# Sum of the two channel tiles from the fifth image to the last but one, with folded weights split straight from PSUM

## What was changed

- Images 3 and 4, (1, 0) and (1, 1), and the last one, (7, 1), stay raw; the sum of the tiles is made for the fifth to the fifteenth. Two images more are unrolled out of the loop.
- GpSimd's one-time work (differences of the projection weights, sums and differences of the band, sum of w2) is cut into pieces and put in other places, most of them later.
- w2's high part is made by VectorE directly from PSUM (before: VectorE made w2_raw, GpSimd w2_hi); its low part is read from PSUM by one operation with two ALU steps. GpSimd rebuilds w2_raw as high plus low for the summed weights.
- VectorE makes phi's low part ahead of the second half's theta_low, and o_in's first low part ahead of the second pooling of g.
- In the last two images some orders change: the second half's shift rows come ahead of the subtraction, the last image takes output tile 0 ahead of tile 1, and VectorE copies it out (`out_of_psum`) without the subtraction.

The diff without its first part, which only renames semaphores:

```diff
--- before.py
+++ after.py
...
@@ -240,6 +242,10 @@
 
             return upto(per_image, i, par, within) - 2 * per_image
 
+        def from_fifth(per_image, i, par, within):
+
+            return upto(per_image, i, par, within) - 4 * per_image
+
         def following(i, par):
             return (i, 1) if par == 0 else (i + 1, 0)
 
@@ -250,7 +256,9 @@
 
             image(0, 0)
             image(0, 1)
-            with engine.Fori(1, PAIRS - 2) as i:
+            image(1, 0)
+            image(1, 1)
+            with engine.Fori(2, PAIRS - 2) as i:
                 image(i, 0)
                 image(i, 1)
             for i in (PAIRS - 2, PAIRS - 1):
@@ -266,11 +274,14 @@
         def has_next_but_one(i, par):
             return not (is_number(i) and i == PAIRS - 1)
 
-        def has_next_but_two(i, par):
-            return not is_number(i) or 2 * i + par + 3 < B
-
-        def is_raw(i):
-            return is_number(i) and i == 0
+        def has_summed_next_but_two(i, par):
+            return not is_number(i) or 2 * i + par + 3 < B - 1
+
+        def is_raw(i, par):
+            return is_number(i) and (i < 2 or (i, par) == (PAIRS - 1, 1))
+
+        def is_first_summed(i, par):
+            return is_number(i) and (i, par) == (2, 0)
 
         def is_last(i, par):
             return not has_next(i, par)
@@ -352,7 +363,7 @@
             def x_edges(i, par):
                 for h in range(2):
                     sp.wait_ge(x_lo_ready[h], from_second(1, i, par, 1))
-                tiles = slice(0, CT if is_raw(i) else 1)
+                tiles = slice(0, CT if is_raw(i, par) else 1)
                 high, low = x_hi[:, par, tiles], x_lo[:, par, tiles]
                 stack_edges(x_edge[:, par, tiles], x_edge_loaded[par], (high, high, low))
 
@@ -393,7 +404,7 @@
                 if has_next(i, par):
                     x_edges(*following(i, par))
                 else:
-                    for h, f in ((0, 1), (0, 0), (1, 0)):
+                    for h, f in ((0, 0), (0, 1), (1, 0)):
                         cols = slice(h * HALF, (h + 1) * HALF)
                         sp.wait_ge(out_evacuated[h][f], upto(1, i, par, 1))
                         sp.dma_start(out_v[2 * i + par][:, f, cols], y[:, par, f, cols]).then_inc(y_stored[par], 16)
@@ -476,35 +487,45 @@
                 pool.wait_ge(g_w_loaded, 16)
                 nc.gpsimd.tensor_tensor(proj_d[:], proj_raw[:, 1], proj_raw[:, 0], ALU.subtract).then_inc(proj_d_ready, 1)
 
-            def projection_difference_parts():
+            def thetaphi_difference_parts():
                 pool.wait_ge(proj_d_ready, 1)
-                pool.wait_ge(phi0_copied[0], 1)
-                nc.gpsimd.tensor_copy(tp_dw[:, 0:2], tp_d).then_inc(proj_dw_hi_ready, 1)
-                nc.gpsimd.tensor_copy(g_hi_dw[:], g_d).then_inc(proj_dw_hi_ready, 1)
-                pool.wait_ge(proj_dw_hi_ready, 2)
-                nc.gpsimd.tensor_tensor(tp_dw[:, 2:4], tp_d, tp_dw[:, 0:2].bitcast(F32), ALU.subtract).then_inc(proj_dw_ready, 1)
-                nc.gpsimd.tensor_tensor(g_lo_dw[:], g_d, g_hi_dw[:].bitcast(F32), ALU.subtract).then_inc(proj_dw_ready, 1)
-
-            def w2_high():
+                nc.gpsimd.tensor_copy(tp_dw[:, 0:2], tp_d).then_inc(tp_dw_hi_ready, 1)
+                pool.wait_ge(tp_dw_hi_ready, 1)
+                nc.gpsimd.tensor_tensor(tp_dw[:, 2:4], tp_d, tp_dw[:, 0:2].bitcast(F32), ALU.subtract).then_inc(tp_dw_ready, 1)
+
+            def g_difference_parts():
+                pool.wait_ge(proj_d_ready, 1)
+                nc.gpsimd.tensor_copy(g_hi_dw[:], g_d).then_inc(g_dw_hi_ready, 1)
+                pool.wait_ge(g_dw_hi_ready, 1)
+                nc.gpsimd.tensor_tensor(g_lo_dw[:], g_d, g_hi_dw[:].bitcast(F32), ALU.subtract).then_inc(g_dw_ready, 1)
+
+            def w2_sum():
+
+                pool.wait_ge(w2_ready, 1)
+                nc.gpsimd.tensor_tensor(w2_raw[:], w2_hi[:].bitcast(F32), w2_lo[:].bitcast(F32), ALU.add).then_inc(w2_raw_ready, 1)
                 pool.wait_ge(w2_raw_ready, 1)
-                nc.gpsimd.tensor_copy(w2_hi[:], w2_raw[:]).then_inc(w2_hi_ready, 1)
-
-            def w2_sum():
-
                 nc.gpsimd.tensor_tensor(w2_s[:], w2_raw[:, 0:P], w2_raw[:, P:C], ALU.add).then_inc(w2_s_ready, 1)
+
+            def w2_sum_high():
                 pool.wait_ge(w2_s_ready, 1)
                 nc.gpsimd.tensor_copy(w2_hi_s[:], w2_s[:]).then_inc(w2_s_hi_ready, 1)
+
+            def w2_sum_low():
                 pool.wait_ge(w2_s_hi_ready, 1)
                 nc.gpsimd.tensor_tensor(w2_lo_s[:], w2_s[:], w2_hi_s[:].bitcast(F32), ALU.subtract).then_inc(w2_s_lo_ready, 1)
 
-            def band_combined():
+            def band_sum():
 
                 nc.gpsimd.tensor_tensor(band_c[:, 0], band[:, 0, 0:P], band[:, 0, P:C], ALU.add).then_inc(band_c_ready, 1)
+
+            def band_difference():
                 nc.gpsimd.tensor_tensor(band_c[:, 1], band[:, 0, 0:P], band[:, 0, P:C], ALU.subtract).then_inc(band_c_ready, 1)
 
-            def band_combined_parts():
+            def band_combined_high():
                 pool.wait_ge(band_c_ready, 2)
                 nc.gpsimd.tensor_copy(band_hi_c[:], band_c[:]).then_inc(band_c_hi_ready, 1)
+
+            def band_combined_low():
                 pool.wait_ge(band_c_hi_ready, 1)
                 nc.gpsimd.tensor_tensor(band_lo_c[:], band_c[:], band_hi_c[:].bitcast(F32), ALU.subtract).then_inc(band_c_lo_ready, 1)
 
@@ -522,10 +543,8 @@
                                         ALU.subtract).then_inc(prob_lo_ready, 1)
 
             own_tiles()
-            projection_difference()
             x0_low(1, 1)
             phi0_copy(0)
-            projection_difference_parts()
             pool.wait_ge(phi0_lo_ready, 2)
             pool.wait_ge(phi0_copied[0], 1)
             pool.wait_ge(phi0_copied[1], 1)
@@ -536,16 +555,16 @@
             x_low(0, 1, 1)
             band_low()
             edge_weights()
-            w2_high()
+            band_sum()
             prob_low(0, 0, 0)
-            add_tiles(1, 0, 0)
-            w2_sum()
             prob_low(0, 0, 1)
             x_low(1, 0, 0)
-            add_tiles(1, 0, 1)
+            projection_difference()
+            thetaphi_difference_parts()
+            band_difference()
             x_low(1, 0, 1)
-            add_tiles(1, 1, 0)
-            band_combined()
+            w2_sum()
+            w2_sum_high()
 
             def image(i, par):
                 if is_first(i, par):
@@ -553,19 +572,22 @@
                 if has_next(i, par):
                     pool.wait_ge(theta_lo_ready, upto(2, *following(i, par), 1))
                     prob_low(i, par, 0)
-                    if is_second(i, par):
-                        add_tiles(1, 1, 1)
                     pool.wait_ge(theta_lo_ready, upto(2, *following(i, par), 2))
                     pool.wait_ge(phi_ready, from_second(1, *following(i, par), 1))
                     prob_low(i, par, 1)
                 for h in range(2):
                     if has_next_but_one(i, par):
                         x_low(i + 1, par, h)
-                    if is_second(i, par) and h == 0:
-                        band_combined_parts()
-                    if has_next_but_two(i, par):
+                    if has_summed_next_but_two(i, par):
                         ni, npar = following(i, par)
                         add_tiles(ni + 1, npar, h)
+                    if h == 0 and is_second(i, par):
+                        w2_sum_low()
+                        band_combined_high()
+                    elif h == 0 and is_number(i) and (i, par) == (1, 0):
+                        g_difference_parts()
+                    elif h == 0 and is_number(i) and (i, par) == (1, 1):
+                        band_combined_low()
 
             over_images(pool, image)
 
@@ -579,10 +601,11 @@
 
             def x_high(i, par, h):
                 cols = slice(h * HALF, (h + 1) * HALF)
-                if is_second(i, par):
-                    act.wait_ge(x_loaded[h][par], 16)
+                if is_raw(i, par):
+                    act.wait_ge(x_loaded[h][par], 16 * (i + par))
                 else:
-                    act.wait_ge(u_ready[h], from_third(1, i, par, 1))
+                    act.wait_ge(u_ready[h], from_fifth(1, i, par, 1))
+                if not is_second(i, par):
                     act.wait_ge(x_used[h], upto(2, i, par, -2))
                 nc.scalar.copy(x_hi[:, par, :, cols], x_raw[:, par, :, cols]).then_inc(x_hi_ready[h], 1)
 
@@ -988,14 +1011,15 @@
                 nc.vector.tensor_tensor(rows[:, tiles, :], row, own_rows(tiles),
                                         ALU.mult).then_inc(shift_rows_ready, 1)
 
-            def w2_whole():
+            def w2_high():
                 dve.wait_ge(w2_done, 1)
                 dve.wait_ge(gamma_loaded, 16)
-                nc.vector.tensor_scalar(w2_raw[:], w2_ps, gamma_sb[:, 0:1], None, ALU.mult).then_inc(w2_raw_ready, 1)
```

(60 more changed lines are left out.)

## The computation

```python
theta = jnp.einsum('bchw,kc->bkhw', x, theta_w).reshape(B, C // 8, HW).transpose(0, 2, 1)
phi = _pool2(jnp.einsum('bchw,kc->bkhw', x, phi_w)).reshape(B, C // 8, HW // 4)
beta = jax.nn.softmax(jnp.einsum('bnk,bkm->bnm', theta, phi), axis=-1)
g = _pool2(jnp.einsum('bchw,kc->bkhw', x, g_w)).reshape(B, C // 2, HW // 4)
o_in = jnp.einsum('bcm,bnm->bcn', g, beta).reshape(B, C // 2, H, W)
o = jnp.einsum('bchw,kc->bkhw', o_in, o_w)
x = gamma * o + x
# the filter: tpl is the 256 x 256 circular band made of the 27 taps
inhib = jnp.einsum('fc,bchw->bfhw', tpl, x)
return x + inhib
```

## Baseline

| quantity | value |
| --- | --- |
| device time, median of 3 runs | 278.09 us (277.76 to 279.19) |
| profiled execution: time, span | 277.84 us, 276.1 us |
| TensorE (PE) busy | 266.0 us (96%), 1196 matmuls |
| ScalarE (ACT) busy | 245.6 us (89%) |
| VectorE (DVE) busy | 244.3 us (88%) |
| GpSimd (POOL) busy | 191.3 us (69%) |
| chain that ended last | PE 84%, DVE 11%, DMA 2%, issue 1%, ACT 1% |
| granted TensorE clock | 0.999 |

### Profiler output for the unedited kernel

The page is one execution under the profiler, slowest core; times in us unless marked ns, Lnnn a source line. Parts: engine busy times, 40 slices in busy tenths (PEclk is TensorE's granted clock), DMA queues, the critical chain, the costliest instruction groups (busy, mean ns, idle before and its releaser), DMA issues.

```text
span 276.1 us, 4480 instructions
## 1 busy us (share of the span) xinstructions
PE 266.0 (96%) x1196; PEld 205.7 (74%) x1196; DVE 244.3 (88%) x442; ACT 245.6 (89%) x547; POOL 191.3 (69%) x120
## 2 busy tenths in 40 slices
PE   7797998999999999999999999999999999999993
PEld 3475776777877777887877788777778878777772
DVE  4999899898989989898998989899898989999853
ACT  4898997899998999999899999989999999998762
POOL 2798898958786786878678587867868786746000
PEclk9999999999999999999999999999999999999999
DMA  7978055163544515455452635546163644114034
GB/s 208 251 203 217 16 182 169 52 169 134 188 165 161 171 56 169 145 189 161 160 155 80 176 129 189 161 161 187 49 180 124 192 160 167 33 75 123 2 152 153
DMA packets 17382, 40.12 MB, mean 145 GB/s; under 512 B 2654, under 2 KB 3578, under 8 KB 17214
## 3 DMA queue, kind: packets, MB, share of 16 engines
q1 hardware_dynamic: 16682, 39.53, 45.7%
q10 hardware_dynamic: 688, 0.46, 0.5%
HBM read 17.45 MB, written 16.78 MB: 124 GB/s over the span
## 4 chain that ended last, share of the span: by engine, by line
PE 84%; DVE 11%; DMA 2%; issue 1%; ACT 1%; SPq 0%; DVEq 0%
PE psY L1123 9%; PE psY L1099 7%; PE psY L1100 7%; PE psY L1101 7%; PE psV L1258 6%; PE psY L1258 5%; PE psY L1241 5%; PE psV L1241 4%; PE psY L1264 3%; PE psX L1165 3%; PE psV L1264 3%; PE psZ L1165 3%; PE psY L1247 3%; PE psV L1101 3%; PE psV L1099 3%; PE psV L1100 3%
## 5 line engine op out<-in xcount | busy, mean ns | idle before, releaser
L521 POOL TENSOR_TENSOR prob_lo<-prob,prob_hi 128x1024 fp32r<-128x1024 f32 x30 | 72.1, 2403 | 40.6 <-DVE phi_aug L830 23.1
L470 POOL TENSOR_TENSOR x_lo<-x_raw,x_hi 128x1024 fp32r<-128x1024 f32 x30 | 72.0, 2399 | 17.2 <-ACT x_hi L587 16.7
L515 POOL TENSOR_TENSOR x_raw<-x_raw 128x512 f32<-128x512 f32 x28 | 36.6, 1308 | 0.0
L587 ACT CAST x_hi<-x_raw 128x1024 fp32r<-128x1024 f32 x30 | 31.8, 1060 | 0.9 <-POOL x_raw L515 0.4
L609 ACT ACTIVATE psZ<-psZ,neg_max 128x256 f32<-128x256 f32 x60 | 27.5, 468 | 0.0
L609 ACT ACTIVATE psX<-psX,neg_max 128x256 f32<-128x256 f32 x60 | 26.8, 446 | 0.2 <-DVE neg_max L879 0.2
L591 ACT COPY thetaphi_rest<-psY 64x512 f32<-64x512 f32 x30 | 17.5, 584 | 8.1 <-PE psY L1123 7.7
L792 DVE TENSOR_REDUCE phi_pool<-thetaphi 32x128 f32<-32x512 f32 x30 | 20.2, 674 | 1.0
L805 DVE TENSOR_TENSOR theta_aug<-thetaphi,theta_aug 32x512 fp32r<-32x512 f32 x30 | 20.4, 680 | 0.5
L799 DVE TENSOR_TENSOR thetaphi<-psY,thetaphi_rest 64x512 f32<-64x512 f32 x30 | 20.3, 677 | 0.4
L792 DVE TENSOR_REDUCE g_pool<-psY 128x128 f32<-128x512 f32 x28 | 19.4, 691 | 0.9
(11 more groups left out here) (251 smaller groups left out, 830.3 us busy)
## 6 DMA issues: line engine op xcount, KB each, us to landing
x_raw<-x SPq DMA_DIRECT2D x30, 512.0 KB, 4.6
out<-y SPq DMA_DIRECT2D x15, 1024.0 KB, 4.0
x_edge<-x_hi SPq DMA_DIRECT2D x56, 52.0 KB
x_edge<-x_lo SPq DMA_DIRECT2D x28, 52.0 KB
x_raw<-x SPq DMA_DIRECT2D x4, 256.0 KB, 4.4
x_edge<-x_hi SPq DMA_DIRECT2D x8, 104.0 KB
out<-y SPq DMA_DIRECT2D x3, 256.0 KB, 2.1
x_edge<-x_lo SPq DMA_DIRECT2D x4, 104.0 KB
```

What stands on the lines that cost most here:

```text
L470: nc.gpsimd.tensor_tensor(x_lo[:, par, :, cols], x_raw[:, par, :, cols], x_hi[:, par, :, cols].bitcast(F32), ALU.subtract).then_inc(x_lo_r ...
L515: nc.gpsimd.tensor_tensor(x_raw[:, par, 0, cols], x_raw[:, par, 0, cols], x_raw[:, par, 1, cols], ALU.add).then_inc(u_ready[h], 1)
L521: nc.gpsimd.tensor_tensor(prob_lo[:, h], prob[:, h], prob_hi[:, h].bitcast(F32), ALU.subtract).then_inc(prob_lo_ready, 1)
L587: nc.scalar.copy(x_hi[:, par, :, cols], x_raw[:, par, :, cols]).then_inc(x_hi_ready[h], 1)
```

## Forecast, written ahead of the run

TensorE was taken as the limit between the ends, so only its waits there could return. Minus 2.5, plus 1.4, minus 0.6, with 0.2 us kept back, gave minus 1.5 us: 276.6 us, between 275.7 and 277.9 us.

## On the chip

Faster: a run takes 1.4% less time than it did.

The changed kernel takes 274.17 us (median of 4 runs, 273.39 to 274.82) against 278.11 us. The ratio is 0.9857 with a 95% interval of 0.9837 to 0.9878: 1.4% faster, 3.9 us, where 1.5 us were forecast. Measured once more beside experiments 2 to 4, it took 273.69 us, ratio 0.9844 (0.9824 to 0.9863); the experiments are compared with this number.

A forecast was written before the change was run, and what follows sets the result against it.

The forecast's parts named there:

- Between the ends TensorE is the limit, so nothing comes back there: Between first 45 us and last 14 us: TensorE busy 9 tenths or more, matmuls every 0.23 us; only waits outside return.
- 2.5 us of waits come back at the front: First 45 us: TensorE's waits for w_lo and phi_aug return 2.5 us, less what GpSimd's later prob_lo may keep.
- The three waits: TensorE at the front: 0.9 us for w_lo, and two for phi_aug of 0.6 us and 1.0 us.
- w2's low part, read from PSUM, takes about 0.5 us and VectorE has 1.7 us in hand: Front, VectorE: 2.25 us becomes about 0.5 us, covering the w_lo wait and phi_aug's shorter wait of 0.6 us.
- The 1.0 us wait of the third image goes, by GpSimd's sums and by phi's low part: Front: phi_aug's longer wait, 1.0 us, goes as GpSimd's sums beside the casts vanish and phi's low part comes sooner.
- Six corner matmuls cost 1.4 us: Three more raw images add two corner matmuls each, 0.23 us apiece: four at the front, two near the end.
- The end gains 0.6 us and pays two corner matmuls: End: independent copies save 0.5 us, last shift rows first perhaps 0.1 us; two added corner matmuls cost 0.23 us each.
- The way to the other side: Front's waits only move, to prob_lo and the next image's phi_aug, while all six corner matmuls are paid: about 279.3 us.

The follow-up runs named there:

- experiments 2 to 4: Changed kernel with o_in's low part back: 276.45 us; with w2 as before: 275.05 us; with images 3 and 4 summed, GpSimd's one-time work as before: 276.04 us.

## Afterwards

### Why the prediction was wrong: the middle put at nothing, the front too small

**The main cause.** The kernel became 3.9 us faster (278.11 to 274.17 us) because TensorE stopped losing time in two places. About 3 us net came between images 1 and 5, where VectorE's subtraction for w2's low part (2.25 us, now 0.48 us) and its casts of phi (2.51 us, now 0.90 us) had been held up beside GpSimd's low part of the probabilities and its sums. Another 0.8 us came from images 5 to 16, where TensorE had waited on every image for the low part of o_in. Measured from the first transposed scores of one image to those of another, image 1 to 5 became 2.96 us shorter, 5 to 16 0.79 us, and what lies behind 0.17 us. The forecast was 1.5 us for the whole: about 1.6 us net at the front, nothing in the middle.

**"Between the ends TensorE is the limit, so nothing comes back there" was wrong.** This is the step that failed in kind. The page counts TensorE as busy at 9 tenths and more, and that was taken to mean that it lost nothing. It did wait: its weight loads stood still 3.7 us in total over ten images for o_in's low part. The matmuls are booked at 0.39 us each but follow each other every 0.23 us, so a gap of 0.1 us between two of them does not show as idle. The matmul that needs o_in's low part started 0.32 to 0.35 us behind the one ahead of it in each image, and 0.23 us in the changed kernel. With only o_in's low part moved one place forward the old kernel took 276.65 us (ratio 0.9959), and its images 5 to 16 took 175.40 instead of 176.35 us. With it moved back in the changed kernel that took 276.45 us instead of 273.69 us. The forecast had no term for it. The Trainium skill says of matmul busy time, in Perfetto Trace Analysis, section "Identifying the Most-Contended Engine", that it "is not a good measure of how close you are to roofline"; this case agrees, with TensorE busy for 119.27 of the 120 us from 80 to 200 us in the changed kernel with o_in's low part moved back, which is 2.8 us slower than the changed kernel with 119.72 us.

**"2.5 us of waits come back at the front" was mis-sized.** The three waits were named rightly and all went. Measured from start to start of the matmuls instead of by the idle time printed beside them, they were larger. For w2's low part the rows are

```profile
22.10 0.39 PE L1241 MATMUL psY<-prob_hi,gT_lo 128*128 128x512 f32 x1
23.40 0.50 PE L1099 MATMUL psV<-x_hi,band_hi 128*128 128x512 f32 x1 [0.91 <-DVE w_lo L998]
```

which is 1.30 - 0.23 = 1.07 us lost, where the row says 0.91 us, because a record of 0.39 us runs 0.16 us past the usual next start. The three come to 1.07 + 0.69 + 1.2 = about 3.0 us. Image 1 to 5 became 2.96 us shorter although four corner matmuls of 0.23 us were added, so 3.9 us of losses went there, against the forecast's 2.5 us. The remaining 0.9 us are losses of under 0.3 us each, which had no term and which no run takes apart.

**"w2's low part, read from PSUM, takes about 0.5 us and VectorE has 1.7 us in hand" was right in size and wrong as a cause by itself.** It takes 0.48 us. Alone, on the old kernel, it gave 277.69 us, no measurable difference: GpSimd's sums then stood beside VectorE's operations on phi, which took 0.71 and 0.63 us there (0.28 and 0.42 us in the changed kernel), and TensorE waited 1.11 us for them. The gain needs both this and GpSimd at rest. With w2 made as before in the changed kernel image 1 to 2 took 17.35 us; with images 3 and 4 summed and GpSimd's one-time work as before it took 17.24 us; in the old kernel it was 17.43 us, and with both parts changed 15.76 us. The prediction added the terms as if they were independent.

**"The 1.0 us wait of the third image goes, by GpSimd's sums and by phi's low part" was right, but it was the sums alone.** With one sum of tiles moved on GpSimd behind the low part of the probabilities in the old kernel, the distance from image 2 to 3 fell by 1.00 us (18.05 to 17.05 us). With phi's low part put back in the changed kernel it took 273.55 us, no slower at all. In the changed kernel with o_in's low part moved back, VectorE's path from thetaphi's sum to o_in's low part took 7.33 us an image, where the old kernel, with phi's low part behind theta_low, took 7.20 us. So the early phi may cost something while o_in's low part comes late; that was read from two timelines and not tested by itself.

**"Six corner matmuls cost 1.4 us" was right as a count and a pitch** (1202 matmuls instead of 1196, 0.23 us each), **and it was cheap for what it came with.** With images 3 and 4 summed and GpSimd's one-time work as before, so that four of the six are left out, the kernel was 2.35 us slower, not faster (276.04 us). How this divides between the raw images and the new places of the one-time work was not measured. Moving alone was not enough on the old kernel: with w2 from PSUM and w2's sum moved behind the fourth image's sum of tiles the second image gained 1.2 us and the third lost 2.2 us (278.49 us in all).

**"The end gains 0.6 us and pays two corner matmuls" was right within 0.1 us up to the last copy.** With the old end put back in the changed kernel, image 15 to the last copy took 0.19 us more, where 0.6 - 0.5 = about 0.1 us was forecast. But in the version with the old end the last store landed about 0.6 us sooner behind the last copy, and it took 272.97 and 273.24 us, as fast as the changed kernel or a little faster. The cause of the landing is open.

**The way to the other side.** The prediction's strongest counter-case was that the front's waits only move while all corner matmuls are paid, which it put at 279.3 us (its own terms give 278.1 + 1.4 = 279.5 us). Waits did move when w2's low part was made from PSUM alone (277.69 us), or with w2's sum moved as well (278.49 us). One sum of tiles moved alone kept about 0.4 of its 1.0 us (277.44 us). All parts together did not behave so.

### What to carry to other kernels

A TensorE that the page shows busy all the time can still lose 0.1 to 0.4 us at a wait: compare the starts of its matmuls with their usual pitch, and use the waits of the weight loads to find the place, not the price. Before moving GpSimd's work to a quieter place, check each VectorE operation with two operands in SBUF that it will stand beside, and the casts, and consider doing less of it in the first images, even for a few more matmuls. Parts that relieve one chain together should be priced together: one at a time they may show little or nothing.

### What the runs showed of the hardware that was not expected

- A VectorE subtraction of two SBUF operands waited for a whole GpSimd operation. It took 2.83 us beside one of 2.40 us, and 0.68 us otherwise; 1.39 us when it met the last 0.8 us of one. Operations with one operand in PSUM kept their time beside the same GpSimd work (w2's low part, 0.48 us). The Trainium skill, SBUF — State Buffer, section "Terms", has the two engines share a port pair by a lock for a whole instruction, so that the loser "fully blocks"; these traces agree. The casts, with a single SBUF input, were held up as well (2.51 us for two beside GpSimd's low part of the probabilities and its sum of tiles, 0.90 us in the changed kernel). GpSimd can be the one held up: its sum of tiles took 1.73 us instead of 1.29 us where it met the late VectorE subtraction.
- The looped part of the program takes 32.03 us for two images and the written-out part 31.84 us. With the loop written out the looped images took 31.84 us too, but the whole time did not fall (273.43 us against 272.97 and 273.24 us).
- The start, up to the first transposed scores, took 17.43 us in one trace and 18.79 us in another of one and the same kernel. In the second TensorE waited 0.4 us for a load of x; how the rest of the difference arises was not traced.
